# One-hots by src in the merged stage: compared on VectorE in place of loaded from memory

## The diff under test

The one-hots for the sums of the merged stage are no longer loaded. VectorE compares them into the same place, `oht_g[8:16]`, as BF16 (twice as wide as the loaded FP8), so that each of the two buffers now holds two blocks, not four; there are two comparisons a group, each put between VectorE's copy of a pick and its addition to the nodes. TensorE waits for the comparison at every second block. The counts of the shared semaphore `q.oh` shift in the later stage.

```diff
+        oh_joint = [oht_g[:, 8 + 4 * h:12 + 4 * h, :].rearrange("p s w -> p (s w)").rearrange(
+            "p (b n k) -> p b n k", n=P, k=K) for h in range(2)]
...
-                def ones(j, h):
-                    sp.dma_start(together(oht_g[:, 8 + 4 * h:12 + 4 * h, :]), blocks(ones_d, 4 * j, 4, SL // 2)).then_inc(
-                        joint_ones[h], 16)
...
                             load(j + 2, g % 2)
-                            sp.wait_ge(q.mm, j + (q.t0 + 1))
-                            sp.nop(nofuse=True)
-                            ones(j + 2, g % 2)
...
                             if e == 0:
-                                pe.wait_ge(joint_ones[u], 32 * i + (g // 2 * 16 + 16))
                                 pe.wait_ge(q.red, t - 1)
+                            if e % 2 == 0:
+                                pe.wait_ge(q.oh, 8 * i + (2 * g + e // 2 + 1))
                             pe.wait_ge(q.got[4 * g + e], 16 * i + (16 * q.g0 + 16))
                             pe.nop(nofuse=True)
-                            mm = chunk_sum(g, u, e, eight(oht_g[:, 8 + 4 * u + e, :]))
+                            mm = chunk_sum(g, u, e, [oh_joint[e // 2][:, e % 2, :, k] for k in range(K)])
...
+            def two(to, k, j):
+                return dve.tensor_tensor(
+                    to, loc[k][:, bass.ds(j * (2 * K), 2 * K)].rearrange("p (b k) -> p b k", k=K).unsqueeze(2).to_broadcast(
+                        [P, 2, P, K]),
+                    iota_loc[:, :, :].unsqueeze(1).to_broadcast([P, 2, P, K]), ALU.is_equal)
...
-                def body(i, first):
+                def pair(p, u):
+                    two(oh_joint[u], 1, p).then_inc(q.oh, 1)
+
+                def body(i, first, last=False):
...
                             for e in range(4):
                                 picked(TURN * i + (r.n0 + 4 * g + e), 4 * g + e, first and g < 2)
+                                if e % 2 == 0 and not (first and g + e == 0) and not (last and g == 3 and e == 2):
+                                    pair(8 * i + (2 * g + e // 2 + 1), 1 - e // 2)
                                 if not (first and g == 0):
...
-                loop(dve, body)
+                for u in range(2):
+                    pair(u, u)
+                body(0, True)
+                with dve.Fori(1, NI - 1) as i:
+                    body(i, False)
+                body(NI - 1, False, True)
```

More of the change, by code:

```diff
@@ L327, in build @@
         joint_load = [sem(f"joint_load{s}") for s in range(2)]
-        joint_ones = [sem(f"joint_ones{s}") for s in range(2)]
         joint_out = [sem(f"joint_out{s}") for s in range(4)]
@@ L561, in joint @@
                     load(h, h)
-                    ones(h, h)
                 with sp.Fori(0, NI - 1) as i:
@@ L905, in chunk_sum @@
                     mm = pe.matmul(ps[:, 2 * u + e // 2, e % 2 * 256:e % 2 * 256 + HW],
-                                   oh_sum[u][:, e, :, k] if one_hots is None else one_hots[:, k * P:(k + 1) * P],
+                                   oh_sum[u][:, e, :, k] if one_hots is None else one_hots[k],
                                    ring[:, 4 * g + e, k * HW:(k + 1) * HW], start=k == 0, stop=k == K - 1,
@@ L942, in body @@
                         else:
-                            pe.wait_ge(q.oh, 4 * i + (g + 1))
+                            pe.wait_ge(q.oh, 4 * i + (2 * NQ + g + 1))
                         for e in range(4):
@@ L949, in body @@
                         for e in range(4):
-                            mm = chunk_sum(g, u, e, eight(oht_g[:, 4 * g + e, :]) if q.k == 1 else None)
+                            mm = chunk_sum(g, u, e, [eight(oht_g[:, 4 * g + e, k * P // 2:(k + 1) * P // 2])
+                                                     for k in range(K)] if q.k == 1 else None)
                             if e == 3:
```

## The computation

```python
def _demo_layer(h, src, dst, deg_pos, inv_deg, Wg, Wl, Ws, b):
    g = h @ Wg
    neigh_mean = segment_sum(h[dst], src, num_segments=h.shape[0]) * inv_deg[:, None]
    extra = neigh_mean @ Wl + h @ Ws
    return elu(g + deg_pos[:, None] * extra + b)
...
# the second network takes every edge in both directions
ei = concatenate([edge_index, edge_index[:, ::-1]], axis=0)
...
neighbors_sum = relu(segment_sum(neighbor_emb, node_i, num_segments=N))
```

## Where the time went without the edit

| | |
|---|---|
| time, median of 3 runs | 9617.37 us (9608.22 to 9624.15) |
| the profiled execution's own time | 9606.42 us |
| its span | 9604.6 us |
| busy over the span | PE 6594.0 (69%), DVE 5951.8 (62%), POOL 4757.6 (50%), ACT 3698.9 (39%) |
| `oht_g<-ones`, one load | 256.0 KB, x408 over the kernel |
| `oht_g<-oht`, one load | 256.0 KB, x544 over the kernel |
| merged stage, roughly | 7740 to 8590 us |
| the stage after it (sums by dst) | roughly 8590 to 9280 us |

### Profiler output for the unedited kernel

The page is one execution under the profiler, slowest core; times in us unless marked ns, Lnnn a source line. Parts: engine busy times, 40 slices in busy tenths (PEclk is TensorE's granted clock), DMA queues, the critical chain, the costliest instruction groups (busy, mean ns, idle before and its releaser), DMA issues.

```text
span 9604.6 us, 193424 instructions
## 1 busy us (share of the span) xinstructions
PE 6594.0 (69%) x46642; PEld 5845.8 (61%) x46642; DVE 5951.8 (62%) x16064; ACT 3698.9 (39%) x9003; POOL 4757.6 (50%) x4833
## 2 busy tenths in 40 slices
PE   7899999940079998655566675657664566656667
PEld 6788889940079997555445665446653455545556
DVE  8899997520076665554775445854448756546657
ACT  0011110000068887776593112951126954431111
POOL 0027777777734444776005662036640056647760
PEclk5555555555589999777799997999987988878876
DMA  9988887666589998878499994998974999987770
GB/s 383 391 279 199 199 198 179 157 157 158 149 273 326 332 331 283 239 237 215 146 396 315 302 301 106 394 342 294 302 197 158 393 353 352 353 237 218 213 188 14
DMA packets 1665463, 2463.57 MB, mean 256 GB/s; under 512 B 985413, under 2 KB 1057081, under 8 KB 1665385
## 3 DMA queue, kind: packets, MB, share of 16 engines
q1 hardware_dynamic: 1325672, 1499.58, 46.0%
q0 software_dynamic: 292608, 911.36, 32.7%
q10 hardware_dynamic: 47104, 51.75, 2.5%
HBM read 1435.51 MB, written 1022.63 MB: 256 GB/s over the span
## 4 chain that ended last, share of the span: by engine, by line
DMA 24%; PE 22%; issue 16%; DVE 14%; POOL 13%; ACT 7%; ACTq 2%; DVEq 2%; SPq 1%; POOLq 0%
PE ps L830 10%; DMA frows<-by_src 10%; POOL by_src L645 9%; DMA oht_g<-ones 4%; DMA ring<-gathered,gidx 4%; PE ps L823 3%; PE ps L905 3%; DMA rows<-by_src,gidx 2%; DMA gathered<-ring 2%; ACT ring L1204 2%; DVE mask L1484 2%; POOL ring L720 2%; POOL ring L700 2%; DVE ohj L1393 2%; DVE prod L1471 2%
## 5 line engine op out<-in xcount | busy, mean ns | idle before, releaser
L720 POOL DMA_INDIRECT ring<-gathered,gidx x2176 | 2130.3, 979 | 2634.6 <-DMA gathered<-ring 1584.4
L645 POOL DMA_INDIRECT by_src<-prow,ppos x1562 | 1524.2, 976 | 1108.7 <-DMA ppos<-pos 636.2
L823 PE MATMUL ps<-hring,oht_g 128*128 128x192 bf16 x8704 | 1031.7, 257 | 659.5 <-DMA oht_g<-oht 255.4
L1561 DVE TENSOR_REDUCE red<-ps 128x256 f32<-128x768 f32 x680 | 649.4, 955 | 1108.3 <-PE ps L905 934.9
L830 PE MATMUL ps<-frows,hring 128*128 128x193 f32 x4352 | 954.1, 368 | 533.4 <-DMA frows<-by_src 335.8
L823 PEld LDWEIGHTS ps<-hring,oht_g 128*128 128x128 fp8e4 x8704 | 713.6, 101 | 905.7 <-issue 867.7
L830 PEld LDWEIGHTS ps<-frows,hring 128*128 128x128 f32 x4352 | 799.1, 213 | 616.6 <-issue 412.7
L905 PE MATMUL ps<-ring,oht_g 128*128 128x192 bf16 x7616 | 921.0, 270 | 257.7 <-DMA ring<-gathered,gidx 122.5
L1639 DVE CAST ring<-ps 128x384 bf16<-128x384 f32 x1632 | 838.8, 553 | 254.8 <-PE ps L823 220.0
L788 PE MATMUL ps<-snap,oht_e 98*128 98x98 f32 x3130 | 956.0, 445 | 0.0
L905 PEld LDWEIGHTS ps<-ring,oht_g 128*128 128x128 fp8e4 (+1 forms) x7616 | 735.8, 109 | 350.8 <-issue 312.8
(11 more groups left out here) (240 smaller groups left out, 12635.4 us busy)
## 6 DMA issues: line engine op xcount, KB each, us to landing
gathered<-ring SPq DMA_DIRECT2D x408, 768.0 KB, 5.8
by_src<-zeros SPq DMA_DIRECT2D x34, 6272.0 KB, 46.6
frows<-by_src SPq DMA_DIRECT2D x544, 392.0 KB
oht_g<-oht SPq DMA_DIRECT2D x544, 256.0 KB, 5.9
gathered<-got SPq DMA_DIRECT2D x136, 776.0 KB, 6.2
oht_g<-ones SPq DMA_DIRECT2D x408, 256.0 KB
prow<-in_edge_attr_n SPq DMA_DIRECT2D x284, 352.0 KB
gathered<-frows SPq DMA_DIRECT2D x136, 384.0 KB
```

The source lines that it names most:

```text
L645: pool.indirect_dma_start(out=table, out_offset=bass.IndirectOffsetOnAxis(ap=ppos[:, s, j:j + 1], axis=0), in_=prow[:, s, j, :], in_offset ...
L720: pool.indirect_dma_start(out=ring[:, c, :], out_offset=None, in_=rows_of, in_offset=offsets(g, c % 4)).then_inc(q.got[c], 16)
L823: mm = pe.matmul(ps[:, bank + k // 2, k % 2 * HW:(k % 2 + 1) * HW], eight(one_hots)[:, k * P:(k + 1) * P], parts, start=True, stop=True, s ...
L1561: return dve.tensor_reduce(red[:, u, :, 0:D], sums_of(bank)[:, :, 0:HW].rearrange("p b (a d) -> p b d a", d=D), AX.X, ALU.add)
```

## Forecast, written ahead of the run

The merged stage was taken as bound by transfers, then by three close floors giving some 5.6 us a group: 40 us from about 112 groups plus 15 us from the last 24, 55 us less, so 9563 us (9505 to 9607, 8 of 10).

## Timing with the edit

Run time stayed within half a per cent, down by 0.46%.

The changed kernel takes 9576.92 us (median of 5, 9561.80 to 9583.01) beside 9617.37 us before (9608.22 to 9624.15): a ratio of 0.9954, 95% interval 0.9940 to 0.9969, so 30 to 58 us less. The profiled execution has a span of 9578.2 us.

What follows compares the result with a forecast made beforehand.

Steps and rivals of the forecast that it cites:

- bound by transfers: Merged stage, 7940 to 8400 us: DMA engines busy 0.99 at 352 GB/s, no compute engine above 64%.
- The floor of the bytes: Merged stage: 256 KB less of 2.1 MB a group, at the same rate, puts the DMA floor at about 5.2 us.
- A comparison: VectorE, merged stage: 0.68 us per 1024 columns; two add 1.4 us to 3.6, about 5.0 us a group.
- Gathers beside comparisons: GpSimd, merged stage: 1065 ns each plus 0.27 us of issue, so four need some 5.3 us a group.
- three floors: Merged stage: transfers, VectorE with waits and GpSimd at 5.2 to 5.5 us, together some 5.6 us a group.
- the first 112 groups: Merged stage before its last 24 groups: 0.35 us less a group, 40 us in all.
- The last 24 groups: End of the merged stage, 8.0 us a group at 246 GB/s: VectorE has room, 0.6 us less each, 15 us.
- The way to the other side: Merged stage: comparisons delay PSUM-freeing copies, gathers slow; 6.3 us a group, kernel about 9655 us; slower given 0.09.

## Afterwards

### Why the forecast came true, and where it did not

The forecast was 55 us less, and 40 were measured. The kernel got faster because the merged stage no longer loads 256 KB a group, in a stage where the DMA engines were 0.99 busy: with that load left out and nothing put in its place the kernel took 9536.6 us beside 9598.8 us of the kernel before, 0.72% less. The comparisons give a third of it back: added on VectorE to the kernel that still loads, they cost 0.25%, 9623.6 us. The difference, 0.47%, is what the changed kernel shows (0.46%). Whether the load was worth its bytes (256 KB at 351 GB/s, 0.75 us a group) or TensorE's own wait for it (76.7 us over 90.6 groups, 0.85 us) is not told apart: the load without the wait was not tried.

Point by point:

- The stage was forecast to be bound by transfers. It largely was: asking for one of the two loads earlier, with all bytes kept, brought the kernel before only 0.19%, at a DMA share of 1.00. Not the bytes alone, though: this edit raised the rate from 351 to 368 GB/s, and TensorE then waited 141.4 us in 540 us for the other load, which was still asked for late.
- The floor of the bytes after the change was forecast at 5.2 us a group, at the rate of the kernel before. The stage did not get there: it runs at 5.68 us. Only when the load that is left was asked for ahead of the group's second store, not behind it, did it run at 5.22 us (9503.1 us in all). The floor itself lies lower, as the rate is not fixed: the same bytes without comparisons went at 5.05 us and 362 GB/s.
- A comparison was forecast at 0.68 us and VectorE at about 5.0 us a group. They are 0.688 us and 4.62 us (439.28 us over 95.0 groups). VectorE is busy 81% of the stage and was no floor.
- Gathers beside comparisons were forecast at 1065 ns with 0.27 us of issue, four of them at 5.3 us. They take 990 ns, and 0.305 us pass between two that follow each other (0.27 was an average over all gathers, those without such a gap included): 5.2 us a group. This floor was about right, and it is the one that the kernel reaches once its load is asked for early.
- The forecast had three floors, of transfers, VectorE and GpSimd, at 5.2 to 5.5 us, and said that together they give some 5.6 us a group. The number was 5.68, so the first 112 groups gave 30 us (671.9 us before, 642.2 after), not 40, and the reason is another. This is the step that failed, and that 5.6 came near is luck: the forecast saw TensorE's wait for the transposed one-hots, the load that is left, and put it down to the bytes. The stage is held by the round trip of that load: the transposed one-hots of the group after next are asked for when the copies of all four picks are done and both stores are issued, and with two buffers TensorE stands until they land. The picks waited 145.4 us for that load in 540 us; issued between the stores, with the same bytes and the same comparisons, they waited 21.1 us. The load was then asked for 1.6 us sooner after the group's last pick, and from issue to landing it took 5.6 us beside 5.7 (medians), so the transfer was no faster, it was asked for and landed sooner. On the order in the queue the Trainium skill ("DMA: Bandwidth & Descriptors", "Queues, rings and completion order") states that each DMA engine consumes the descriptors of a ring in order. No run here tells what the place ahead of one 384 KB store did by itself.
- The last 24 groups were forecast to gain 15 us. They gave 10 (188.8 us before, 178.7 after). They take some 7.5 us each, and 177.8 us in all with the load asked for early, so the order of the requests is not what holds them; what does stays open.
- The way to the other side was that comparisons delay the copies that set PSUM free, and so TensorE's next pick, up to 6.3 us a group. It is real but small. TensorE's waits for copies of picks sum to 5.6 us in 540 us before, 6.9 with neither load nor comparisons, and 23.2 after the change, 0.17 us a group more than without comparisons. The three largest of them after:

```profile
PE ps L816 <- DVE oh_s L1710: 9.0, 30, 0.6
PE ps L816 <- DVE frows L1710: 5.7, 7, 1.0
PE ps L816 <- ACT frows L1245: 5.3, 24, 0.3
```

A second path leads through the stores, and SyncE's wait for the copies shows it. Of the list of its waits, the last store of every second group (from `layers`), before:

```profile
SPq L552 <- ACT layers L1250: 44.3, 35, 2.3
SPq L552 <- DVE layers L1709: 17.7, 10, 1.9
```

and after:

```profile
SPq L549 <- DVE layers L1710: 52.4, 37, 1.9
SPq L549 <- ACT layers L1245: 14.4, 10, 1.8
```

ScalarE's copy used to be the last one there, and now it is VectorE's, which stands behind a comparison. The load is asked for behind that store, on the mean 1.77 us after the group's last pick, and 1.63 us with neither load nor comparisons. How the 0.25% divides between these two paths is not shown. With the load asked for early the comparisons still seem to cost 0.12%, within the scatter; there they act through the gathers (996 ns in place of 946), which set the pace.

### What to carry to other kernels

In a stage where the DMA engines are busy nearly all the time, a load taken away is worth its time only until the next wait takes over. Look for that wait beforehand among the loads that are left: when each is asked for, behind which stores, and how many buffers it has. A load that TensorE waits for is asked for as soon as its buffer is free, not behind stores that wait for copies; this edit was worth more (0.59% after the change) than the change itself, and only 0.19% while the other load was still there and asked for late. And do not take a floor from one busy share: in the same stretch 0.98 stood for 351 GB/s before and for 338 GB/s with neither load nor comparisons, and a kernel with the same bytes as that one reached 362.

### What the runs showed of the hardware

- A busy share near one does not fix the rate. In the same stretch the DMA engines moved 351 GB/s at 0.98 before, 323 at 0.95 after, 338 at 0.98 with neither load nor comparison, and 368 at 1.00 in the kernel before with the early load.
- GpSimd's gathers take 946 to 947 ns where VectorE compares nothing and 990 to 996 ns where it compares 1024 BF16 columns twice a group (959 ns where it compares 512 and then 256 columns in their place, beside all the loads). It is not a general slowing. In the changed kernel, from 7800 to 8340 us, 60 of 382 gathers take over 1.0 us, up to 1485 ns, and each of these started while a comparison was running and ended some 0.82 us after it; the median stays at 949 ns, and gathers that were under way when a comparison started show nothing. The Trainium skill ("SBUF — State Buffer", "Who interferes with whom") infers that such an operation with two tensors, `tensor_tensor`, leaves descriptor generation on GpSimd alone. The trace differs, and the measurement decides: a gather that starts beside such a comparison is held up.
- The comparison of BF16 columns takes 286, 418, 688 and 1214 ns for 256, 512, 1024 and 2048 columns, close to a line of 0.52 ns a column and 0.15 us.
